# A quantised feed-forward layer as one block, its weights rounded in the layer before

## What was changed

The weights of the quantised layer are rounded on VectorE during the first five steps of the latent attention's last batch, and turned in three tasks in steps 12 to 14 of it. Each batch's maximum of x is taken by VectorE as soon as that batch is normalised. The four blocks of the quantised layer become one; ScalarE loads its table for Silu at the start. VectorE multiplies and adds the rounding constant in one instruction, and clips the bf16 values after ScalarE has lowered them. The down product is computed with the output columns on partitions, scaled per partition by ScalarE, and transposed back by TensorE; VectorE adds the residual straight from PSUM. GpSimd's memset of the hidden values' unused rows follows the first all-reduce. In both layers with experts GpSimd drains after its last scatter. ON_ACT is False, so the branches under it build nothing.

```diff
@@ -2403,7 +2404,12 @@
                 late.setdefault(s0 + 6 + i, []).append(u)
             for i, u in enumerate(todo[4:]):
                 (late, early)[i % 2].setdefault(s0 + 9 + i // 2, []).append(u)
-    for i, c in enumerate("WXGHIY"):
+    s0 = (BT - 1) * NB
+    for i in range(5):
+        late.setdefault(s0 + i, []).append(("N", BT - 1, i))
+    for i in range(3):
+        late.setdefault(s0 + 12 + i, []).append(("Z", BT - 1, i))
+    for i, c in enumerate("WXGHIYD"):
         late.setdefault(NG + 1, []).append((c, BT - 1))
     order = head(0) + [u for s in range(NG + 2) for u in early.get(s, []) + late.get(s, [])]
     values = {}
@@ -2411,12 +2417,12 @@
         for i, ts in enumerate(((0, 1), (2,), (3,), (4,)) if n < NG // NT - 1 else (range(5),)):
             values[NT * n + 5 + i] = (n, ts)
     ring = (7, 0, 1, 2, 3, 4, 5, 6)
-    singles = [u for u in order if u[0] in "TUQKCVW"]
...
@@ -2499,6 +2506,13 @@
                     k0, kn = KT[u[2]]
                     src = LT[:, k0:k0 + kn] if u[2] < 4 else XNT[:, :]
                     ins = mm(o[0:kn], src, w["wkv"][:, S:2 * S], start=True, stop=True)
+                elif kind == "Z":
+                    pe.wait_ge(wq_done, 1)
+                    for c, (_, cn) in enumerate(IC):
+                        if u[2] < 2:
+                            ins = nc.tensor.transpose(o[:, c * P:c * P + cn], wq[0:cn, 3 * u[2] + c, :], k.ident[0:cn, 0:cn])
+                        else:
+                            ins = nc.tensor.transpose(o[0:cn, c * P:(c + 1) * P], wq[:, 6 + c, 0:cn], k.ident)
                 elif kind == "W":
                     pe.wait_ge(c_taken, NP_ * (b + 1))
                     for t in range(NT):
...
@@ -2585,6 +2599,9 @@
 
             def misc(u):
                 kind, b = u[0], u[1]
+                if kind == "N" and u[2] == 0:
+                    act.wait_ge(wf["landed"], 16)
+                    nc.scalar.activation(q.e[:, :], wf["clip"], ACT.Exp, scale=-1.0).then_inc(exped, 1)
                 if u not in at_a:
                     return
...
@@ -2706,6 +2730,38 @@
                     k.norm_stats(dve, Y[:, :, :], step, b)
                 elif kind == "Y":
                     k.norm_apply(dve, normed, b, b)
+                elif kind == "D":
+                    dve.wait_ge(normed, NT * (b + 1))
+                    step(v.tensor_reduce(q.xtop[:, b:b + 1], x, mybir.AxisListType.XY, ALU.max, apply_absolute_value=True))
+                elif kind == "N":
+                    round_weights(u[2])
+
+            def round_weights(i):
+                rows = wf["gate_up"].rearrange("p (c n) -> p c n", n=P)
+                both = 6 * P + wf["down"].shape[1]
+                flat = wq[:, :, :].rearrange("p c n -> p (c n)")
+                if i == 0:
+                    dve.wait_ge(wf["landed"], 16)
+                    step(v.memset(q.lower[:, :], -ROUNDER))
+                    step(v.memset(q.upper[:, :], ROUNDER))
+                    step(v.tensor_reduce(q.wsc[:, 0:6], rows, AX, ALU.max, apply_absolute_value=True))
+                    step(v.tensor_reduce(q.wsc[:, 6:7], wf["down"], AX, ALU.max, apply_absolute_value=True))
+                    return
+                step.wait()
+                if i == 1:
+                    dve.wait_ge(exped, 1)
+                    step(v.tensor_scalar(q.wsc[:, :], q.wsc[:, :], 1.0 / QMAX, None, ALU.mult))
+                    step(v.tensor_scalar(q.sc[:, 0:2], q.e[:, :], 1.0, None, ALU.add))
+                    step.wait()
+                    step(v.reciprocal(q.winv[:, :], q.wsc[:, :]))
+                    step(v.reciprocal(q.sc[:, 0:2], q.sc[:, 0:2]))
+                elif i == 2:
+                    step(v.tensor_tensor(wq[:, 0:6, :], rows, q.winv[:, 0:6].unsqueeze(2).broadcast_to([P, 6, P]), ALU.mult))
+                    step(v.tensor_scalar(flat[:, 6 * P:both], wf["down"], q.winv[:, 6:7], None, ALU.mult))
+                elif i == 3:
+                    step(v.tensor_scalar(flat[:, 0:both], flat[:, 0:both], ROUNDER, -ROUNDER, ALU.add, ALU.add))
+                else:
+                    v.tensor_scalar(flat[:, 0:both], flat[:, 0:both], -QMAX - 1.0, QMAX, ALU.max, ALU.min).then_inc(wq_done, 1)
 
             for u in head(0):
...
@@ -2884,6 +2940,7 @@
                 if i + XRING < T:
                     pool.wait_ge(x_turned, i + 1)
                     disp.gather(XG[:, i % XRING, :], i + XRING).then_inc(gathered[i % XRING], 16)
+            nc.gpsimd.drain()
             def add(b):
...
+class Quantised:
...
+                for c, (_, cn) in enumerate(IC):
+                    ins = nc.tensor.matmul(PS[:, b % 2, :], q.downT[0:cn, c, :], HQ[0:cn, b % 2, c * S:(c + 1) * S],
+                                           start=(c == 0), stop=(c == 2))
+                ins.then_inc(dt_ready, 1)
+                pe.wait_ge(ot_done, b + 1)
+                for t in range(NT):
+                    ins = nc.tensor.transpose(PS[:, 4 + b, t * P:(t + 1) * P], OT[:, b % 2, t * P:(t + 1) * P], k.ident)
+                ins.then_inc(d_ready, 1)
+                if b:
+                    k.norm_tensor(pe, normed, turned, b - 1, b - 1)
+            k.norm_tensor(pe, normed, turned, BT - 1, BT - 1)
+
+        @block.gpsimd
+        def _(pool):
+            pool.wait_ge(part_max, 1)
+            nc.gpsimd.partition_all_reduce(sc[:, 2:3], sc[:, 5:6], P, bass.bass_isa.ReduceOp.max).then_inc(all_max, 1)
+            pool.wait_ge(all_max, 1)
+            nc.gpsimd.memset(HALL[96:P, :, 2 * S:3 * S], 0.0).then_inc(zeroed, 1)
+            pool.wait_ge(part_max, 2)
+            nc.gpsimd.partition_all_reduce(sc[:, 2:3], sc[:, 5:6], P, bass.bass_isa.ReduceOp.max).then_inc(all_max, 1)
+            for b in range(BT):
+                k.norm_gpsimd(pool, b, b)
 
+            nc.scalar.activation(warm[:, :], q.upper[:, :], ACT.Silu)
...
+            def lowered(b):
+                act.wait_ge(ht_done, b + 1)
...
+                if b >= 2:
+                    act.wait_ge(dt_ready, b - 1)
+                nc.scalar.activation(HQ[:, b % 2, :], HT[:, b % 2, :], ACT.Identity,
+                                     bias=q.lower[:, 0:1]).then_inc(hq_done if ON_ACT else hq_low, 1)
...
+            lowered(0)
+            for b in range(BT):
+                if b + 1 < BT:
+                    lowered(b + 1)
+                act.wait_ge(dt_ready, b + 1)
+                if b >= 2:
+                    act.wait_ge(d_ready, b - 1)
+                nc.scalar.activation(OT[:, b % 2, :], PS[:, b % 2, :], ACT.Copy, scale=dcol[:, 0:1]).then_inc(ot_done, 1)
+                if b:
+                    k.norm_scalar(act, turned, b - 1, b - 1)
+            k.norm_scalar(act, turned, BT - 1, BT - 1)
...
+            def number(o, src):
+                return v.tensor_scalar(o, src, sc[:, 4:5], ROUNDER, ALU.mult, ALU.add)
...
+            def scales(i):
+                dve.wait_ge(all_max, i + 1)
+                step(v.tensor_scalar(sc[:, 3:4], sc[:, 2:3], sc[:, i:i + 1], 1.0 / QMAX, ALU.mult, ALU.mult))
+                step.wait()
+                step(v.reciprocal(sc[:, 4:5], sc[:, 3:4]))
...
+                step.wait()
...
+            v.tensor_reduce(sc[:, 5:6], q.xtop[:, :], AX, ALU.max).then_inc(part_max, 1)
+            scales(0)
             cut(0)
+            step(v.tensor_scalar(sxw[:, :], wsc[:, 0:6], sc[:, 3:4], None, ALU.mult))
             cut(1)
+            limit(0)
+            step.wait()
             for b in range(BT):
                 for c, (_, cn) in enumerate(IC):
                     dve.wait_ge(silued, 3 * b + c + 1)
                     v.scalar_tensor_tensor(HALL[0:cn, b, c * S:(c + 1) * S], PS[0:cn, 2 * c + 1, :], sxw[0:cn, 3 + c:4 + c],
                                            SG[0:cn, c, :], ALU.mult, ALU.mult).then_inc(h_done, 1)
-                if b + 2 < BT:
-                    cut(b + 2)
+                    if c == 0 and b + 2 < BT:
+                        cut(b + 2)
+                    if c == 1 and b + 1 < BT:
+                        limit(b + 1)
+                if b == 0:
+                    dve.wait_ge(zeroed, 1)
                 dve.wait_ge(h_done, 3 * b + 3)
                 step(v.tensor_reduce(top[:, b:b + 1], HALL[:, b, :], AX, ALU.max, apply_absolute_value=True))
             step.wait()
-
-    k.stage("gateup", ["xq_done", "x_turned", "xq_taken", "g_ready", "silued", "h_done", "steps"], gate_up)
...
+            dve.wait_ge(all_max, 1)
             v.tensor_reduce(sc[:, 5:6], top[:, :], AX, ALU.max).then_inc(part_max, 1)
-            v.tensor_scalar(diag[:, :], k.ident, wsc[:, 6:7], None, ALU.mult).then_inc(diag_done, 1)
-            dve.wait_ge(all_max, 1)
-            step(v.tensor_scalar(sc[:, 3:4], sc[:, 2:3], sc[:, 1:2], 1.0 / QMAX, ALU.mult, ALU.mult))
+            scales(1)
+            hidden_cut(0)
+            step(v.tensor_scalar(dcol[:, :], wsc[:, 6:7], sc[:, 3:4], None, ALU.mult))
             step.wait()
...
+            hidden_cut(1)
```

(198 more changed lines are left out.)

28 lines of the change are left out of this document (21 added, 7 removed).

## What the kernel has to compute

```python
def _act_fake_quant(x, clip_factor):
    scale = jax.nn.sigmoid(clip_factor) * jnp.max(jnp.abs(x)) / QMAX
    return jnp.clip(_ste_round(x / scale), -QMAX - 1.0, QMAX) * scale

def _weight_fake_quant(w):
    scale = jnp.max(jnp.abs(w), axis=1, keepdims=True) / QMAX
    return jnp.clip(_ste_round(w / scale), -QMAX - 1.0, QMAX) * scale
xq = _act_fake_quant(x, clip_x[0])
gate = jnp.einsum('bsh,ih->bsi', xq, _weight_fake_quant(w_gate))
up = jnp.einsum('bsh,ih->bsi', xq, _weight_fake_quant(w_up))
h = _act_fake_quant(jax.nn.silu(gate) * up, clip_down[0])
return jnp.einsum('bsi,hi->bsh', h, _weight_fake_quant(w_down))
...
x = _layernorm(x + _L2_xattn_ref(ctx_1024, x, ...), axis=-1)
x = _layernorm(x + _L2_ffn_ref(x, L2_ffn_clip_x, L2_ffn_clip_down, L2_ffn_w_gate, L2_ffn_w_up, L2_ffn_w_down), axis=-1)
```

## Where the time went without the edit

| what | us |
|---|---|
| median of three runs (lowest, highest) | 2000.73 (1998.43, 2002.78) |
| the profiled execution, its own time | 2000.51 |
| the profiled execution, span of the trace | 1998.7 |
| latent attention: first tasks of the last product to last normalised tile | 1356.3 to 1370.0 |
| first block of the quantised layer: VectorE's first instruction | 1370.31 |
| gate and up block: VectorE's first instruction | 1381.09 |
| hidden scale block: VectorE's first instruction | 1405.15 |
| down block: VectorE's first instruction | 1407.25 |
| next attention: TensorE's first weight load | 1435.60 |
| in the first block: the eight VectorE instructions from the weights' maxima to their clip (0.95, 0.51, 0.17, 0.20, 0.96, 0.40, 0.74, 0.74) | 4.67 |
| in the first block: TensorE's nine transposes of the weights | 2.08 |
| down block, each batch: ScalarE's lowering of the hidden values to bf16 | 1.58 |
| down block, each batch: VectorE's residual add and statistics / its normalising | 2.3 / 1.1 |

### One profiled run, no edit

One profiled execution on the slowest core, in us unless ns is written; L12 is line 12 of the kernel. 1 busy time (PEld: TensorE's weight loads), 2 busy tenths in 40 slices (PEclk: granted clock), 3 DMA queues, 4 the chain that ended last, 5 costly groups with the idle time before them and its releaser, 6 DMA issues. The chain is left out here.

```text
span 1998.7 us, 32389 instructions
## 1 busy us (share of the span) xinstructions
PE 1597.1 (80%) x11384; PEld 962.9 (48%) x11422; DVE 1341.3 (67%) x3123; ACT 1030.5 (52%) x1937; POOL 453.3 (23%) x657
## 2 busy tenths in 40 slices
PE   4779947888778999967789999984378888798692
PEld 3546632332465666644544444442244545466582
DVE  3646667888474676765556767675779999575534
ACT  2326636888424445436355555552247666464462
POOL 1110011111234666642200000001310110200475
PEclk8989967989879999988789999996589999898797
DMA  4100012211057888850000000000122120001213
GB/s 120 42 1 2 1 41 80 74 58 46 1 177 287 323 331 329 321 204 1 1 1 1 1 1 1 1 1 19 32 75 64 54 64 12 1 2 43 72 53 86
DMA packets 72187, 151.12 MB, mean 76 GB/s; under 512 B 9682, under 2 KB 56059, under 8 KB 66939
## 3 DMA queue, kind: packets, MB, share of 16 engines
q1 hardware_dynamic: 61851, 136.25, 20.0%
q0 software_dynamic: 4992, 10.23, 1.7%
q10 hardware_dynamic: 5184, 2.55, 0.5%
HBM read 124.46 MB, written 29.26 MB: 77 GB/s over the span
## 5 line engine op out<-in xcount | busy, mean ns | idle before, releaser
L759 DVE TENSOR_REDUCE l1aM<-PS 128x2 f32<-128x1024 f32 x128 | 150.7, 1217 | 33.5 <-PE PS L553 33.1
L163 POOL TENSOR_SCALAR rstd<-MV 128x2 f32<-128x2 f32 (+1 forms) x100 | 26.2, 262 | 573.8 <-DVE MV L131 568.9
L695 ACT ACTIVATE l1aE<-PS 128x1024 f32<-128x1024 f32 x128 | 125.8, 1026 | 24.1 <-PE PS L577 22.2
L2627 ACT COPY PT<-PS 128x512 f32<-128x512 f32 x128 | 69.2, 589 | 93.6 <-PE PS L2538 93.3
L759 DVE TENSOR_REDUCE l3aM<-PS 128x2 f32<-128x256 f32 (+3 forms) x128 | 102.1, 817 | 13.6 <-PE PS L555 11.3
L2717 DVE TENSOR_REDUCE M<-PS 128x1 f32<-128x589 f32 x128 | 92.4, 763 | 27.0 <-PE PS L2527 26.8
L1758 PE MATMUL PS<-WB,H 128*128 128x512 f32 x234 | 106.9, 593 | 0.0
L2633 ACT ACTIVATE E<-PS,M 128x589 f32<-128x589 f32 x128 | 95.9, 763 | 17.6 <-DVE M L2717 17.5
L772 DVE SCALAR_TENSOR_TENSOR l3aE<-l3aE,l3aLB 128x2048 f32<-128x2048 f32 (+1 forms) x64 | 96.3, 1527 | 1.4 <-ACT l3aE L695 1.4
L1898 ACT ACTIVATE H<-PS,WB 128x128 f32<-128x128 f32 x156 | 44.6, 368 | 91.0 <-PE PS L1746 90.8
L695 ACT ACTIVATE l3aE<-PS 128x512 f32<-128x512 f32 (+3 forms) x128 | 81.8, 709 | 13.3 <-PE PS L579 13.2
(11 more groups left out here) (671 smaller groups left out, 4259.9 us busy)
## 6 DMA issues: line engine op xcount, KB each, us to landing
WB<-in_experts SPq DMA_DIRECT2D x39, 1286.0 KB
TB<-mixed_tails SPq DMA_DIRECT2D x39, 768.5 KB, 7.0
head_image<-l1aparts SPq DMA_DIRECT2D x48, 128.0 KB, 2.4
head_image<-l3aparts SPq DMA_DIRECT2D x48, 128.0 KB, 2.4
l1aQS<-head_image SPq DMA_DIRECT2D x16, 256.0 KB, 2.8
l1aKS<-head_image SPq DMA_DIRECT2D x16, 256.0 KB, 3.4
l3aQS<-head_image SPq DMA_DIRECT2D x16, 256.0 KB, 3.0
l3aKS<-head_image SPq DMA_DIRECT2D x32, 128.0 KB, 3.2
```

The lines of the kernel that those rows point to most:

```text
L695: nc.scalar.activation(E[:, at:at + 2, q0:S], PS[:, bank:bank + 2, q0:S], ACT.Exp, scale=SCALE).then_inc(exp_done, 1)
L759: v.tensor_reduce(M[:, m % 2, qt, 2 * hp:2 * hp + 2], PS[:, bank:bank + 2, 0:kc], AX, ALU.max, negate=True).then_inc(pair_free, 1)
L2627: nc.scalar.copy(PT[:, n % 2, par, 0:NT, qt * P:(qt + 1) * P], PS[:, slot(x) + 2 * par, :].rearrange("p (t q) -> p t q", t=NT)).then_inc(p ...
```

## Timing with the edit

The kernel needs nearly the same time, 0.31% less.

The changed kernel took 1995.22 us (median of 12 runs, 1988.21 to 2003.30); the kernel before, timed beside it, took 2002.17 us (median of 12). The ratio is 0.9969, 95% interval 0.9954 to 0.9984: 6.2 us less, with 3.2 and 9.2 as the bounds. The profiled execution of the changed kernel took 1991.57 us, its span is 1989.8 us.

A forecast was written before the change was run, and what follows sets the result against it. The prediction took the quantised layer as serial, every block on the path, and the latent attention as paying for added tasks: 2000.7 - 11 + 6 = 1995.7 us, with 0 for the drains, rounded to 1995.5, range 1989 to 2001.

The forecast's parts named there:

- the quantised layer's term: Quantised layer, a serial layer with every block on the path: its savings together forecast as 11 us.
- the drains' term: GpSimd drains in the blocks with experts: forecast as 0, since they fall where GpSimd waits for loads anyway.
- First block of the quantised layer: Block start: one-time all-reduce start cost of 5.88 us remains; first rounding of x about 7 us in, not 10.8; 3.8 saved.
- Gate and up part: Quantised layer: VectorE loses a 0.43 us pass per batch, gains a bf16 clip; 1.5 us saved with earlier table load.
- hidden scale: Quantised layer, scale of hidden values: loses two block ends, 1.3 us saved.
- Down part: Quantised layer: each batch loses the 0.68 us multiply, clip replaces 0.96 us pass; 4.5 us saved despite longer first chain.
- The estimate of 0.5 us for the clip: Down part: a 0.96 us VectorE pass becomes a bf16 clip of, by estimate, 0.5 us.
- Latent attention: Added weights' tasks, maxima and transposes: 5 us that don't fit, 1 us for last batch's maximum at tail; together 6 lost.
- The named way to the slower side: Nearly all 10 us of added tasks paid, bf16 clip no faster than fp32: 2002 us, no improvement; no separate chance given.

## Review

### Why the prediction was right in its number and wrong in its parts

The main cause of the measured 6.2 us is the pair of GpSimd drains. Before, the drain that ends each block with experts took 7.34 and 7.33 us, and no engine worked through its last 4.8 and 5.8 us; the drains behind the last scatters take 7.7 and 8.6 us while GpSimd has nothing to do, and the drains at the blocks' ends then take 0.94 and 0.95, which is GpSimd's last instruction. The gap at the first block's end fell from 5.04 to 0.28 us and that at the kernel's end from 6.75 to 3.41: 8.1 us. The kernel before with nothing but the two drains took 1991.2 us against 2001.2; the changed kernel without them took 2001.1, so all the rest of the change was worth nothing that the times could show.

The prediction was 1995.5 us, a sum of -11 for the quantised layer, +6 for the latent attention and 0 for the drains. Measured was 1995.2. That the number came out right was luck: the quantised layer's term was 8.8 us too large, the drains' term 8.1 us too small and the latent attention's about 2 us too large, and these errors nearly cancelled.

- Drains, taken as 0 because GpSimd waits there anyway: the step that failed, and the largest single one. It priced the new drains, rightly, as hidden, and didn't look at what the drains at the blocks' ends cost in the kernel before. A gap of 5 us between ScalarE's last copy and the next block, with all engines idle, stood in the timeline of the kernel before. Worth 8.1 us in the trace's gaps.
- First block of the quantised layer, -3.8 predicted: the mechanism was right, the all-reduce's start cost was not hidden by an earlier input; its size was too small. The block fell by 2.4 us, as the all-reduce began 7.53 us after the block's first instruction rather than 6.1.
- Gate and up part, -1.5 predicted, -1.1 measured, although the first rounding of x took 1.2 us longer (1.66 against 0.48) beside GpSimd's memset, which the change had moved behind the all-reduce; hidden scale, -1.3 predicted, -1.0 measured: both near.
- Down part, -4.5 predicted, +2.3 measured: wrong in sign. The sum counted what VectorE is spared, but the part is a ring through four engines. The turned product put ScalarE's scaling (0.69 us) and TensorE's transposes (1.11 us) behind a product that itself waits for the batch before; with the product turned back alone the part took 28.5 us and not 30.7. Nor did the shorter pass save anything: with the product turned back the multiply of batch 1 came 0.9 us earlier than in the kernel before, but that of batch 2 0.15 us later. There the product, which waits for the batches before it, sets the pace for VectorE, and the clip, which must follow ScalarE's lowering, put the multiply 1.1 us behind the product's end. That share is read from the traces and not shown by a run of its own. The estimate of 0.5 us for the clip was good (0.56).
- Latent attention, +6 predicted: the weights' tasks cost 2.6 to 3.1 us (last batch 112.7 to 113.2 us with them, 110.1 with them moved into the quantised block), and the last batch's maximum about 0.7 us at the tail. The maxima of the other batches cost nothing that shows: at a clock of 0.94 to 0.95 the first three batches took 271.8, 274.1 and 274.9 us with them and 274.0 and 275.0 without; the changed kernel's own trace has 269.0, at a clock of 0.98. The term was about 2 us too large.

By the places in the trace the change gives 8.1 us by the drains, 2.2 by the quantised block, and pays 3.1 to 4.3 in the latent attention's last batch: 6.0 to 7.2, within the measured 3.2 to 9.2. The named way to the slower side, nearly all of the added tasks paid and a clip in bf16 no faster than in fp32, did not come: of the 7.4 us of VectorE's and TensorE's work for the weights and the last maximum (4.67, 2.08 and 0.69) about half was paid, and the clip took 0.56 us against the 0.96 of the pass that it replaces.

### What to carry to other kernels

Look at the gaps at the ends of blocks, from the last engine's work to the next block's first instruction: after indirect DMAs of GpSimd the drain there can be the longest item, and an explicit drain in an idle place takes it off the path. When work is taken from the busiest engine of a short ring, follow one batch around the ring in order: what is put behind the product can count in full. Here 1.80 us came behind the last batch's product and 0.69 of VectorE's was spared, and VectorE's add came 1.2 us later for it, counted from its add for the batch before. Before work is hung into a busy stage, look for a dead time in its own stage; here a start-up wait of 7.5 us on GpSimd held all of it for nothing.

### What the runs showed of the hardware that was not expected

- In a block with gathers and scatters the first drain of GpSimd ends 6.4 to 6.5 us behind GpSimd's last instruction, in all twelve such drains of the six traces, wherever it stands. Its record takes 7.3 to 8.9 us because it begins before that instruction ends. It is not that the last scatter is under way: in the kernel before that scatter was issued at 885.79 and the drain began at 907.5, with the data landed and loaded back since, and the drain still took 7.34 us. A second drain in the same block took 0.94 to 0.95 us and ended about 0.1 us behind the last instruction. What GpSimd does in the 6.4 us no trace here shows.
- The first all-reduce began 7.5 to 8.2 us after the block's first VectorE instruction in all six kernels, with or without 1.8 us of memset ahead of it, while the second began about 0.1 us after its input was written. By the Trainium skill, "GPSIMD Engine Reference", section "2.1 Instruction dispatch", the first call of a freshly loaded GpSimd kernel pays a load of code of about 6 us. The trace agrees roughly: from the instruction that changes GpSimd's configuration to the all-reduce were 5.9 us before (1372.4 to 1378.3) and 7.1 after (1366.2 to 1373.3), though its input was written at 1365.94. Why the two differ stays open.
- A VectorE pass of 0.48 us took 1.66 us beside a GpSimd memset of 1.80 us, in the changed kernel and in the three variants of it alike.
